# Attention output with two heads in each group of 32 rows, joined on GpSimd before a half-length projection

**Profile.** One profiled execution on the slowest core, in us unless ns is written; L12 is line 12 of the kernel. 1 busy time (PEld: TensorE's weight loads), 2 busy tenths in 40 slices (PEclk: granted clock), 3 DMA queues, 4 the chain that ended last, 5 costly groups with the idle time before them and its releaser, 6 DMA issues. The chain is left out here.

```text
span 1133.4 us, 26371 instructions
## 1 busy us (share of the span) xinstructions
PE 1022.3 (90%) x10720; PEld 911.5 (80%) x10720; DVE 738.2 (65%) x1928; ACT 598.5 (53%) x1062; POOL 409.9 (36%) x542
## 2 busy tenths in 40 slices
PE   2589999999999999999999998239999999999996
PEld 2577888887888888888888777229999999999996
DVE  5588787888887988898888763314453453444541
ACT  3397767767766866876776670105133242242330
POOL 6000003224413413422441334663555555545514
PEclk9799998999998999999999996669999999999998
DMA  7110211212212222121220113130233344234312
GB/s 173 46 47 27 63 52 40 75 41 50 67 44 47 64 49 66 41 76 39 48 69 21 24 20 105 28 93 15 51 89 107 35 110 118 40 113 94 65 17 34
DMA packets 78153, 68.05 MB, mean 60 GB/s; under 512 B 34607, under 2 KB 72920, under 8 KB 77872
## 3 DMA queue, kind: packets, MB, share of 16 engines
q1 hardware_dynamic: 59024, 53.13, 16.8%
q0 software_dynamic: 17408, 12.85, 8.3%
q10 hardware_dynamic: 1600, 0.38, 0.2%
HBM read 36.93 MB, written 20.01 MB: 50 GB/s over the span
## 5 line engine op out<-in xcount | busy, mean ns | idle before, releaser
L1280 POOL DMA_INDIRECT out<-y,lists x64 | 115.8, 1809 | 140.9 <-DVE y L1364 130.6
L1321 ACT ACTIVATE hh<-inner 128x468 fp32r<-128x468 f32 x128 | 72.0, 562 | 171.8 <-PE inner L1410 171.8
L504 POOL DMA_INDIRECT table<-entry,place_i x96 | 142.8, 1487 | 39.1 <-issue 25.5
L1424 PE MATMUL rows<-w2l,hh 128*117 128x256 f32 x512 | 143.7, 281 | 0.0
L597 ACT ACTIVATE probs_all<-score 128x744 f32<-128x744 f32 x128 | 100.8, 789 | 79.7 <-PE score L1132 41.9
L1355 DVE SCALAR_TENSOR_TENSOR hl<-inner,hh 128x468 fp32r<-128x468 f32 x128 | 82.6, 646 | 87.2 <-ACT hh L1321 87.2
L1127 PE MATMUL score<-qm,kh 32*128 32x116 f32 (+2 forms) x1536 | 131.2, 273 | 6.7 <-DVE probs_all L849 4.0
L849 DVE SCALAR_TENSOR_TENSOR probs_all<-score,probs_all 128x744 f32<-128x744 f32 x128 | 118.9, 930 | 25.6 <-ACT probs_all L602 21.7
L475 POOL TENSOR_TENSOR seen<-seen,hot_b 124x8 f32<-124x8 f32 x48 | 10.0, 208 | 314.5 <-DVE hot_b L930 312.0
L1127 PEld LDWEIGHTS score<-qm,kh 32*128 32x128 f32 (+1 forms) x1536 | 101.1, 169 | 27.9 <-DVE probs_all L849 13.8
L992 PE MATMUL work<-mel_wa,xa 120*124 120x256 f32 (+1 forms) x384 | 94.7, 288 | 22.3 <-DMA xb<-xa 22.3
(11 more groups left out here) (185 smaller groups left out, 2720.2 us busy)
## 6 DMA issues: line engine op xcount, KB each, us to landing
probs_all<-in_w_in SPq DMA_DIRECT2D x8, 1024.0 KB, 5.3
xraw<-in_w_out SPq DMA_DIRECT2D x8, 1024.0 KB, 8.4
out<-h SPq DMA_DIRECT2D x16, 372.0 KB
tokens<-xn SPq DMA_DIRECT2D x16, 372.0 KB
xa<-xa SPq DMA_DIRECT2D x16, 310.6 KB
xb<-xa SPq DMA_DIRECT2D x16, 310.6 KB
xraw<-in_x SPq DMA_DIRECT2D x16, 233.8 KB, 4.9
xraw<-in_x SPq DMA_DIRECT2D x16, 232.5 KB, 5.4
```

The costliest lines, as they stand in the source:

```text
L504: pool.indirect_dma_start(out=table_dram[:, :], out_offset=bass.IndirectOffsetOnAxis(ap=place_i[n % 2][:T, c, k:k + 1], axis=0), in_=entry ...
L1280: pool.indirect_dma_start(out=out[:, :], out_offset=bass.IndirectOffsetOnAxis(ap=lists_sb[b][:S, s, 0:1].bitcast(U32), axis=0), in_=y[:S, ...
L1321: act.activation(hh[a][:, t, :], inner[t % 4][:, 0:HALF], ACT.Relu).then_inc(inner_hi, 1)
L1424: last = pe.matmul(rows[s % 2][:S, 0:D], h_[:, t, at:at + S], w_[b][:, t, :], start=(k == 0), stop=(k == 3 * ITILES - 1))
```

**Timings so far.**

| | before |
|---|---|
| median of 3 runs | 1138.22 us (1136.89 to 1139.65) |
| profiled execution | 1135.71 us, span 1133.4 us |
| TensorE busy over the span | 1022.3 us (90%) |
| VectorE busy | 738.2 us (65%) |
| ScalarE busy | 598.5 us (53%) |
| GpSimd busy | 409.9 us (36%) |

**Task.**

```python
# x: (32, 80, 750) mel frames -> 186 tokens of 256 for each of 32 sequences
h = layernorm(patches(x) @ W + b) * gamma + beta
q, k, v = split_heads(layernorm(h) @ w_qkv.T)      # 16 heads of 16
p = softplus(q @ k.T * 16 ** -0.5) ** 2 * causal
attn = p / (p.sum(-1, keepdims=True) + 1e-9)
h = h + (attn @ v) @ w_proj.T + b_proj             # the attention output and its projection
# then: layernorm, router over 8 experts, top 2, capacity 1.25,
# expert MLP 256 -> 1024 -> relu -> 256, weighted scatter-add, residual
```

**Modification.** Two heads now share 32 rows. `v` holds for a pair of heads 16 columns of values of the one, 16 columns of ones, and 16 columns of values of the other; the weighing matmul of the first head reads columns 0 to 31 and that of the second columns 16 to 47. So in the two halves of `u` a head's values stand where its partner has the denominator. `pick` spreads an inverse only over its own head's rows and leaves zero elsewhere, so that after the scaling GpSimd can add the two halves (two additions of 128x372 a pair, `join`), and the projection takes two blocks, with weights reordered on the host and no zero rows. The denominators are gathered by two DMAs of half the size. The first stage's orders of steps are new on every engine: on TensorE the router's matmuls (`logits`, `ranks`) no longer stand directly before scores, and weighing or projection steps alternate with the scores.

```diff
-            p_w = sb("p_w", [P, 4, D])
+            p_w = sb("p_w", [P, CT, D])
...
-            v = [sb(f"v{i}", [P, 2, 3, HEADS, 2 * HS]) for i in range(2)]
+            v = [sb(f"v{i}", [P, 2, 3, HEADS // 2, 3 * HS]) for i in range(2)]
...
+                def join(n, c):
+
+                    pool.wait_ge(attn_made, n * 4 + 2 * c + 2)
+                    pool.tensor_tensor(u[n % 2][:, c, :], u[n % 2][:, c, :], u[n % 2][:, CT + c, :],
+                                       ALU.add).then_inc(heads_joined, 1)
+                    pool.wait_ge(heads_joined, n * 2 + c + 1)
+
                 steps = [
+                    (1, lambda n: join(n, 1)),
+                    (3, lambda n: lists(n, 0)),
+                    (3, lambda n: lists(n, 1)),
+                    (3, lambda n: lists(n, 2)),
                     (2, lambda n: places(n)),
-                    (2, lambda n: lists(n, 0)),
-                    (2, lambda n: lists(n, 1)),
-                    (2, lambda n: lists(n, 2)),
+                    (0, lambda n: join(n, 0)),
                 ]
...
-                        act.activation(v[n % 2][first:last, b, kt, :, 0:HS],
-                                       work[b][first:last, col:col + D].rearrange("p (h d) -> p h d", h=HEADS),
+                        act.activation(v[n % 2][first:last, b, kt].rearrange("p h (s d) -> p s h d", s=3)[:, 0:3:2],
+                                       work[b][first:last, col:col + D].rearrange("p (s h d) -> p s h d", s=2, d=HS),
                                        ACT.Copy).then_inc(v_made, 1)
...
-                        act.activation(u[n % 2][:, 2 * ct + j, :], heads_out[j][:, 0:NP], ACT.Copy).then_inc(u_made, 1)
+                        act.activation(u[n % 2][:, CT * j + ct, :], heads_out[j][:, 0:NP], ACT.Copy).then_inc(u_made, 1)
...
-                    act.dma_start(den[:], u[n % 2][HS:P:2 * HS, :, :]).then_inc(den_moved, 16)
+                    rows = HEADS * DEN_CUT // 2
+                    act.dma_start(den[0:rows, :], u[n % 2][HS:P:2 * HS, 0:CT, :]).then_inc(den_moved, 16)
+                    act.dma_start(den[rows:2 * rows, :], u[n % 2][0:P:2 * HS, CT:2 * CT, :]).then_inc(den_moved, 16)
...
                     if k == 0:
-                        pe.wait_ge(attn_made, n * 4 + 4)
+                        pe.wait_ge(heads_joined, n * 2 + 2)
                         open_bank(0, proj_taken, n + 1)
...
-                    last = products(o, [(one_rows[:, :], p_bias[:])] + [(u[n % 2][:, g, sl], p_w[:, g, :]) for g in range(4)])
+                    last = products(o, [(one_rows[:, :], p_bias[:])] + [(u[n % 2][:, c, sl], p_w[:, c, :]) for c in range(CT)])
...
-                                             values_at[:, b, kt, HT * ct + 4 * half + j, :],
+                                             values_at[:, b, kt, 4 * ct + j, HS * half:HS * half + 2 * HS],
...
-                    (4, lambda n: project(n, 0)),
-                    (5, lambda n: logits(n)),
-                    (3, lambda n: scores(n, 7)),
-                    (4, lambda n: project(n, 1)),
-                    (4, lambda n: project(n, 2)),
-                    (2, lambda n: scores(n, 0)),
...
+                    (3, lambda n: spread_rden(n, (3,))),
+                    (1, lambda n: qk(n, 0, 0)),
+                    (2, lambda n: weigh(n, 3, v[n % 2])),
+                    (1, lambda n: qk(n, 0, 1)),
+                    (2, lambda n: scores(n, 6)),
+                    (3, lambda n: project(n, 0)),
+                    (4, lambda n: logits(n)),
+                    (2, lambda n: weigh(n, 4, v[n % 2])),
+                    (3, lambda n: project(n, 1)),
+                    (2, lambda n: scores(n, 7)),
+                    (3, lambda n: project(n, 2)),
+                    (2, lambda n: weigh(n, 5, v[n % 2])),
+                    (1, lambda n: scores(n, 0)),
...
-    wp_t = np.zeros((heads, 2 * hs, D), w_proj.dtype)
-    wp_t[:, :hs, :] = w_proj.T.reshape(heads, hs, D)
+    wp_t = w_proj.T.reshape(2, 2, 4, hs, D).transpose(0, 2, 1, 3, 4)
+    wv_t = w_qkv[2 * D:].T.reshape(D, 2, 2, 4 * hs).transpose(0, 2, 1, 3)
```

**Effect.** Change in run time: -0.99%.

| | before | after |
|---|---|---|
| median | 1138.34 us (1136.89 to 1139.65, 4 runs) | 1127.29 us (1125.07 to 1128.45, 4 runs) |
| ratio | | 0.9901, 95% interval 0.9882 to 0.9920 |
| profiled execution, its span | 1135.71, 1133.4 us | 1127.28, 1125.6 us |
| TensorE busy | 1022.3 us | 995.1 us |
| mean granted clock of TensorE | 0.945 | 0.932 |

The kernel is 1% faster, 11 us, where 35 us were forecast. The lines of the profile after that answer to the earlier trace rows are windows of all engines, then windows of the matmuls that read `p_w` alone (columns PE and PEld).

A forecast was written before the change was run, and what follows sets the result against it. The prediction took TensorE to set the time in the walk over the pairs: 47 us saved less 12 held back gives 35, and 1138 - 35 gives 1103 us, between 1090 and 1122.

The forecast's parts named there:

- half of the matmuls with p_w go: In the walk over the pairs, half of the 48 projection matmuls per 80 us go, saving 2.8 us a pair.
- what is added is small: On GpSimd, two additions of 128x372, some 0.9 us each, 2 us a pair, with 13 us free of every 20.
- The other way that the forecast named: VectorE's chain, stretched by GpSimd's joins and waits, sets the period 3 us above 40; 1186 us; slower had chance 0.04.
- VectorE and ScalarE hold back about a quarter: In the walk, VectorE, 95% busy and depending on ScalarE and TensorE, holds back 12 of 47 us.
- the overlap: Between last spread and projection, the new order puts products, a weighing and a score step while the projection's join is awaited.
- the end, behind 700 us, comes out about even: After 700 us, half of 7.58 us is saved and a join with semaphores added: even beyond the 47 us.
- the 47 us: Whole-kernel saving from halving the projection's matmuls, if TensorE stays the only limit.

**Why the gain was 11 us and not 35.**

The main cause is idle time of TensorE that the forecast did not have. Half the projection's matmuls went, 44 us of them (94.7 to 51.0 us). But a pair at the full clock fell by 1.2 us (39.7 to 38.45), where a gain of 35 us over sixteen pairs asks for 2.2: TensorE worked 2.6 us less in it and idled 1.4 us more, 2.4 us instead of 1.05, of which 1.7 us are one wait that the new order of steps brought. Between the two profiled executions, whose spans differ by 7.8 us, 27 of the 35 us are missing. An estimate from the lengths of the pairs divides them: about 12 us are missing in the twelve steady pairs at the full clock, 7.6 us went by a later start of the walk, 3.6 us by low stretches, in which TensorE ran at 1.2 GHz instead of 2.4, and the remaining 4 or so in the first and last pairs and behind them.

TensorE's clock carries more time than that share says. With four useless matmuls a pair put into the wait of 1.7 us ahead of the first spreading, a pair at the full clock stayed at 38.44 us, all low stretches of the twelve steady pairs went, and the kernel took 1111.0 us instead of 1127.3. So the low stretches behind that wait cost about 15 us (16 by the medians, 14.6 by the lengths of the pairs). But the kernel before lost 11.0 us in the same way, also in five of twelve pairs, and so only the difference is part of what is missing.

- That half of the matmuls with p_w go, 2.8 us a pair, was nearly right: TensorE's busy time of a pair fell from 38.6 to 36.0 us.
- That what is added is small, some 0.9 us for an addition on GpSimd, was right: an addition took 0.98 us, and without the additions the pair stayed at 38.5 us. TensorE waited for one once from 60 to 700 us, for 1.7 us. Without them the kernel took 1122.6 us, 5 us less, so a small cost isn't excluded. The other way that the forecast named, a pair of 43 us set by VectorE's stretched chain, did not come.
- That VectorE and ScalarE hold back about a quarter held for the old order only. With half the projection alone and the old order a pair fell by 1.8 us where TensorE's work fell by 2.3. In the kernel after, 1.2 came through of 2.6, so more than half was held back.
- The step that failed is the overlap: the forecast took the new order to bring no wait of its own. It looked at the one dependence that the layout adds, from the last spreading over the joins to the projection, and not at the ends of the step list. There the router's transposes now fill `work0` directly before the spreading that needs it, and ScalarE's copy of them stands behind a cast of x. That wait was 0.6 us in the whole walk before and is 23.2 us after; in exchange one of 9.3 us ahead of the router's rank matmuls went. TensorE's idle time rose from 1.05 to 2.4 us a pair, where the forecast's quarter of 2.8 us would have made it about 1.8. Of the 1.0 us that is missing in a pair, the order accounts for 0.45: with the new layout but the old order a pair took 38.0 us. With half the projection alone and the old order it took 37.9, so about 0.4 us was missing without the rest of the change. Moving the cast out of the way freed TensorE 0.9 us earlier, but shortened the pair by 0.2 us only, to 38.2: something else holds it there, and what was not found.
- The sum had no term for the clock and so kept the loss of the kernel before, 11.0 us; the kernel after loses 14.6 us. The new order isn't needed for such a loss: with half the projection alone and the old order it was 11 us, with the new layout and the old order 18 us. What calls up the low stretches in the old order was not tried.
- Nor had it one for the start. The first inverses go out at 100.8 instead of 93.2 us, 7.6 us lost before the steady walk begins. Three kernels with the old order had them at 93.2 to 97.4 us and five with the new one at 100.8 to 103.2, so the order costs some 3 to 10 us here. Part of it may be the clock again: before that DMA TensorE ran at 1.2 GHz for 14 us in the kernel before and for 27 us in the kernel after.
- That the end, behind 700 us, comes out about even beyond the 47 us was close: behind the last inverse DMA 3.5 us were won.

Old and new order hardly differ in total with the new layout (ratios to before 0.986 and 0.990, with intervals that overlap), but for different reasons: the old order has the shorter pair (38.0 us) and the earlier start, and lost 18 us to low stretches in its profiled execution against 14.6.

One moved line takes most of the loss back: with the cast of x behind the two copies the kernel took 1107.4 us, 0.970 of before. That this is near the 1103 us forecast is partly luck. The pair, 38.2 us, is still 0.7 us longer than the 37.5 that 35 us over sixteen pairs give, and the low stretches of the steady pairs, which the forecast had kept with the 1138 us of the kernel before, are gone.

**What to carry to other kernels.**

When work leaves the engine that sets the pace, look at what will now make it wait, first at the place where one iteration's step list meets the next and where a shared PSUM bank is refilled just before it is needed. Read the granted clock pair by pair before and after: behind a wait of 1.7 us, where the clock fell, a pair here took 2.3 to 3.9 us longer. What helped was to bring forward the short copy that ends it or to give the matmul engine something to do meanwhile. The kernel before has low stretches too, so part of what such a remedy gains may have been there to gain without the change.

**What the runs showed of the hardware.**

- In a stream in which TensorE was busy 94% of the time, one short wait a pair went ahead of drops of the clock: 1.7 us idle, and 1 to 2 us after its end TensorE was at 1.2 GHz for 7 to 10 us, in five of twelve pairs. With a wait of 2.0 us and another of 0.7 us behind it the drop came in eleven of twelve pairs, for 10 to 14 us; with 0.8 us in none. The Trainium skill, "TensorE: Matmul & The Clock Gate", Part 1, gives the clock two levels, 1.2 and 2.4 GHz, and says that "the default state is throttled, and activity releases the throttle". The traces agree in the levels: 0.50 and 1.00 are the only ones granted. The Trainium skill, same page, "A second HAM failure mode: psum-queue depth-cycling", tells of another kernel in which the matmul engine idled briefly between groups of matmuls, often enough that its clock swung between the two levels. The swings behind short waits agree with it here; how frequent such waits must be no run shows.
- The length of one wait isn't the whole rule. The kernel before, with 1.05 us idle a pair and no wait in most pairs above 0.8 us, had a drop in five of twelve pairs, while the kernel with the filled wait, with 1.5 us idle, had none. In the kernel before the longest wait, 0.7 us, stands directly before the router's rank matmuls of 8 columns, and the drops begin 2 to 3 us after it. What made the difference wasn't tried and stays open.
- Runs of one kernel followed their mean clock: the kernel without joins took 1126.1 us at 0.934 and 1116.4 us at 0.944.
- GpSimd took 0.98 us to add 128x372 in SBUF, VectorE 0.54 us to multiply the same size with one operand in PSUM, 1.8 times less. The Trainium skill, "GPSIMD Engine Reference", 4.1 "Engine selection", has GpSimd about 2 times slower for two-input operations; the trace comes near it, though its two operations aren't the same. Without the additions a pair was no shorter.
- VectorE's clamp of 128x744, a tensor_scalar within SBUF, mostly took 0.54 us. In the kernel after 34 of 128 took over 0.6 us, up to 1.08, each while GpSimd was adding or issuing indirect stores; without the additions it was 6 of 128, and in the kernel before 5.
